# VectorE's first q by k product of a step behind the four value products, with the queries read from PSUM

**Profiler page.** One profiled execution on the slowest core, in us unless ns is written; L12 is line 12 of the kernel. 1 busy time (PEld: TensorE's weight loads), 2 busy tenths in 40 slices (PEclk: granted clock), 3 DMA queues, 4 the chain that ended last, 5 costly groups with the idle time before them and its releaser, 6 DMA issues. The chain is left out here.

```text
span 2359.5 us, 38042 instructions
## 1 busy us (share of the span) xinstructions
PE 2033.9 (86%) x12661; PEld 1233.4 (52%) x12661; DVE 1758.3 (75%) x4621; ACT 1109.8 (47%) x1861; POOL 854.1 (36%) x1366
## 2 busy tenths in 40 slices
PE   3788999999999999998889988898888976786765
PEld 1233555555555555546667666676666754443333
DVE  5777666666666666631379998999989999899883
ACT  0445555555555555554344333443333435555552
POOL 4334444444444444333124433254532422212221
PEclk8799999999999999999999999999999998988887
DMA  6524233322333332100000000100000000000000
GB/s 172 121 51 102 63 71 73 68 66 56 73 74 73 74 73 65 28 2 37 36 37 19 19 1 37 37 19 19 1 37 37 1 1 1 14 14 14 5 14 14
DMA packets 87877, 101.21 MB, mean 43 GB/s; under 512 B 11129, under 2 KB 82433, under 8 KB 83585
## 3 DMA queue, kind: packets, MB, share of 16 engines
q1 hardware_dynamic: 80834, 94.42, 16.3%
q10 hardware_dynamic: 6848, 4.36, 0.7%
HBM read 68.35 MB, written 29.62 MB: 42 GB/s over the span
## 5 line engine op out<-in xcount | busy, mean ns | idle before, releaser
L794 DVE CUSTOM_DVE_ANT_0 scores<-scores,causal 128x512 f32<-128x512 f32 (+3 forms) x1024 | 474.9, 521 | 309.2 <-PE scores L654 307.9
L501 PEld LDWEIGHTS experts_bank<-w,hidden 128*128 128x128 f32 x4096 | 525.0, 194 | 179.4 <-issue 145.0
L501 PE MATMUL experts_bank<-w,hidden 128*128 128x128 f32 x4096 | 555.3, 280 | 10.7 <-ACT hidden L489 10.7
L995 POOL TENSOR_SCALAR_AFFINE_SELECT probs<-probs 128x256 f32<-128x256 f32 (+1 forms) x448 | 192.1, 443 | 528.2 <-ACT probs L909 524.2
L909 ACT ACTIVATE probs<-turned 128x1024 f32<-128x1024 f32 x320 | 326.4, 1020 | 85.1 <-PE turned L674 56.4
L483 PE MATMUL rest_bank<-xe,w 128*128 128x512 f32 x590 | 312.2, 616 | 44.1 <-ACT hidden L489 29.0
L489 ACT ACTIVATE hidden<-rest_bank 128x512 f32<-128x512 f32 x295 | 174.5, 595 | 371.3 <-PE rest_bank L483 202.9
L472 POOL TENSOR_TENSOR xe<-xn_t,mask_all 128x512 f32<-128x512 f32 x128 | 220.1, 1727 | 201.7 <-ACT xn_t L460 132.2
L489 ACT ACTIVATE hidden<-hidden_bank 128x512 f32<-128x512 f32 x217 | 129.4, 596 | 288.5 <-PE hidden_bank L483 161.1
L483 PE MATMUL hidden_bank<-xe,w 128*128 128x512 f32 x434 | 224.8, 600 | 0.0
L1476 PE MATMUL rest_bank<-hidden,w_out 128*128 128x512 f32 x256 | 142.5, 689 | 51.3 <-ACT hidden L1797 51.1
(11 more groups left out here) (255 smaller groups left out, 3038.5 us busy)
## 6 DMA issues: line engine op xcount, KB each, us to landing
mask_all<-mask_scratch SPq DMA_DIRECT2D x32, 1024.0 KB, 5.1
stack_q<-parts_q SPq DMA_DIRECT2D x96, 128.0 KB, 2.5
stack_k<-parts_k SPq DMA_DIRECT2D x96, 128.0 KB, 2.4
q_stack<-stack_q SPq DMA_DIRECT2D x30, 384.0 KB, 5.9
k_stack<-stack_k SPq DMA_DIRECT2D x30, 384.0 KB, 9.3
x<-in_L_attn_batch_dram SPq DMA_DIRECT2D x16, 256.0 KB, 5.0
w<-in_L_ffn_W_dram ACTq DMA_DIRECT2D x16, 256.0 KB, 3.1
out_dram<-x SPq DMA_DIRECT2D x16, 256.0 KB, 2.3
```

Of the source, the lines that this page charges most:

```text
L501: mm = pe.matmul(bank[:, n * P:(n + 1) * P], m.hidden[:, q % 4, n * P:(n + 1) * P], t.w2[:, k, :], start=False, stop=(k == E * F - 1), ski ...
L794: ins = dve.tensor_tensor_reduce(scores, scores, t.causal[:, N - width:N], 1.0, LOWEST, ALU.add, ALU.max, mx[:, w % 2, e, p, qt:qt + 1])
L995: pool.affine_select(out=diagonals, in_=diagonals, compare_op=ALU.is_ge, fill=0.0, base=0, pattern=[[0, heads.stop - heads.start], [1, P]] ...
```

**Starting point.**

| what | value |
|---|---|
| median of 3 runs | 2365.1 us (2361.17 to 2365.99) |
| the profiled execution's own time | 2361.3 us |
| its span | 2359.5 us |
| PE / DVE / ACT / POOL busy | 2033.9 / 1758.3 / 1109.8 / 854.1 us |
| q by k products (L1566) x68 | 146.3 us busy, 42.3 us idle before them |
| their reductions (L1568) x68 | 146.9 us busy, 2.4 us idle |

**Task.**

```python
q, k, v = split_heads(x @ Wq + bq), split_heads(x @ Wk + bk), split_heads(x @ Wv + bv)
attn_logits = einsum('hbsd,hbtd->hbst', q, k) * scale
attn_logits = attn_logits + _cope(q, attn_logits, pos_emb)   # cumulated sigmoid gates, interpolated positions
attn = softmax(attn_logits, axis=-1)
out = einsum('hbst,hbtd->hbsd', attn, v)
x = x + layernorm(out @ Wo + bo)
```

**Modification.** The queries are no longer copied from PSUM to SBUF by ScalarE: VectorE reads them in their bank, and the weight sums go to another bank (m2). The next queries wait until the step's logits are done. The queries of group 0 are computed one step earlier. The bias product of the projection comes before the wait for the mixture. In the last step the last layer's statistics and additions stand later. The inner weights of the last layer are prepared in row 0 and not before it. And the first logits of a step stand behind the four value products and not in front of them. Some lines of the diff that only drop declarations are left out.

```diff
@@ first half @@
+                    if b == 1 and w == 0 and s == 0:
+                        pe.wait_ge(w_later.s_done, 2)
...
+                    if first and w == 3 and s == 2:
+                        w_later.v_inner_weights(dve, h_bank)
...
-                pe.wait_ge(w_later.s_done, 2)
+                pe.wait_ge(w_later.s_done, 1)
...
-                w_later.v_inner_weights(dve, h_bank)
@@ Step @@
-        self.queries = 0 if keys == 2 else attend + 1 if attend is not None and attend < GROUPS - 1 else None
+        self.queries = 0 if keys == 1 else attend + 1 if attend is not None and attend < GROUPS - 1 else None
@@ TensorE @@
         def pe_queries(pe, i):
-            if i > 1:
-                pe.wait_ge(s_wsum_read, i - 1)
+            if i > 0:
+                pe.wait_ge(s_lg, i)
...
         def pe_weight_sums(pe, i):
             pe.wait_ge(s_p, i)
-            pe.wait_ge(s_q_read, min(i + 1, GROUPS))
+            if i > 1:
+                pe.wait_ge(s_m2_read, i - 1)
             for k in range(0, S, SUMMED_BY):
-                mm = pe.matmul(w_bank[:, 0:SUMMED_BY * G * H], t.ident[:, :],
+                mm = pe.matmul(m2[:, 0:SUMMED_BY * G * H], t.ident[:, :],
...
         def pe_spread(pe, i):
-            if i > 1:
-                pe.wait_ge(s_m2_read, i - 1)
...
         def pe_project(pe, i):
-            pe.wait_ge(s_mixed, i)
+            pe.wait_ge(s_inverse_t, i)
             pe.matmul(m2[:, :].rearrange("p (g d) -> p g d", g=G), m.ones_row[:, :],
                       t.b_o[0:1, :].unsqueeze(1).broadcast_to([1, G, D]), start=True, stop=False, skip_group_check=True)
+            pe.wait_ge(s_mixed, i)
@@ VectorE @@
         def v_logits(dve, own, i, j, lo=0, hi=S):
 
             if j == 0:
-                dve.wait_ge(s_q_read, i + 1)
+                dve.wait_ge(s_q, i + 1)
             keys = keys_of(i)[:, lo:hi, 0:D]
-            own(dve.tensor_tensor(prod[:, lo:hi, :], q[:, j, :].unsqueeze(1).broadcast_to([P, hi - lo, D]), keys, ALU.mult))
+            own(dve.tensor_tensor(prod[:, lo:hi, :], w_bank[:, j * P:(j + 1) * P].unsqueeze(1).broadcast_to([P, hi - lo, D]), keys, ALU.mult))
...
@@ v_step @@
-            if attend and finish:
-                if i % R == 0:
-                    dve.wait_ge(s_m1_read, fill_of["high", i + R - 1] + 1)
-                v_logits(dve, own_m, i, 0)
...
-            if BACK in stages_before:
+            if BACK in stages_before and attend:
                 v_last_stats(dve, own_q, stages_before[BACK])
             if finish:
                 dve.wait_ge(s_p, i)
                 v_values(dve, own_q, i, 0)
-                if MIDDLE in stages_before:
+                if MIDDLE in stages_before and attend:
                     v_last_add(dve, stages_before[MIDDLE])
                 v_weight_sums(dve, own_q, i)
                 v_values(dve, own_q, i, 1)
...
             if finish:
                 v_values(dve, own_q, i, 2)
                 v_values(dve, own_q, i, 3)
-                if BACK in stages_before:
+                if BACK in stages_before and attend:
                     v_last_add(dve, stages_before[BACK])
-            if attend and not finish:
-                dve.wait_ge(s_m1_read, fill_of["high", i + R - 1] + 1)
+                if BACK in stages_before and not attend:
+                    v_last_stats(dve, own_q, stages_before[BACK])
+                    v_last_add(dve, stages_before[MIDDLE])
+            if attend:
+                if i % R == 0:
+                    dve.wait_ge(s_m1_read, fill_of["high", i + R - 1] + 1)
                 v_logits(dve, own_m, i, 0, first_key)
...
             if finish:
                 v_mixed_stats(dve, own_q, i)
+            if BACK in stages_before and not attend:
+                v_last_add(dve, stages_before[BACK])
@@ a_step @@
-                if k == 16 and step.queries is not None:
-                    a_queries(act, step.queries)
...
                 if k == SPREAD_AT and finish:
+                    if not attend:
+                        act.wait_ge(s_z_turned, GROUPS - 1)
...
-                if k == 5 and BACK in stages_before:
+                if k == (5 if attend else 9) and BACK in stages_before:
                     a_last_rows(act, stages_before[BACK])
```

More of the change, by code:

```diff
@@ L1312, in experts_and_mixing @@
     s_spread, s_inverse_t = sem("inverse_sums_spread"), sem("inverse_sums_turned")
-    s_q, s_q_read = sem("queries_product"), sem("queries_copied")
+    s_q = sem("queries_product")
     s_mixed, s_x2 = sem("mixture_copied"), sem("x_after_last")
@@ L1338, in experts_and_mixing @@
         kept = sb("kept", [P, R, N])
-        q = sb("q", [P, G, D])
         kinks = sb("kinks", [P, 2 * NPOS, G, H])
@@ L1623, in v_weight_sums @@
             dve.wait_ge(s_wsum, i)
-            dve.tensor_reduce(wsum[:, :], w_bank[:, 0:SUMMED_BY * G * H].rearrange("p (t n) -> p n t", t=SUMMED_BY),
+            dve.tensor_reduce(wsum[:, :], m2[:, 0:SUMMED_BY * G * H].rearrange("p (t n) -> p n t", t=SUMMED_BY),
                               AX.X, ALU.add).then_inc(s_wsum_read, 1)
@@ L1767, in a_kept_rows @@
             act.activation(kept[:, g % R, :], m1[:, :], ACT.Copy, bias=1.0).then_inc(s_m1_read, 1)
-        def a_queries(act, i):
-            await_(act, passed["scalar"], s_q, i + 1)
-            act.activation(q[:, :, :], w_bank[:, :].rearrange("p (g d) -> p g d", g=G), ACT.Copy).then_inc(s_q_read, 1)
         def a_kink_heights(act, i, j):
```

**Predicted.** The prediction took VectorE to bound the second half and summed its idle time: 19 - 8 - 2 - 1 + 2 = 10 us slower, so 2375 us, range 2358 to 2389.

**After the run.** New time over old: 0.9953, so close to no change.

| | median | lowest to highest |
|---|---|---|
| before | 2364.34 us | 2361.17 to 2365.99 |
| changed | 2353.03 us | 2350.39 to 2355.27 |

The ratio is 0.9953, 95% interval 0.9936 to 0.9971: the change made the kernel 0.47% faster, about 11 us. The forecast was 10 us slower.

What follows compares the result with a forecast made beforehand.

Steps and rivals of the forecast that it cites:

- The moved product costs steps 1 to 10 about 19 us: Ten expert steps: with the first logits pair behind the values, VectorE idles before the weight sums, about 19 us slower.
- the three steps without an experts' sum in front: Among the ten expert steps: claimed to lose 4.6 - 1.3 = 3.3 us each from the moved pair.
- the other seven: Expert steps with an experts' sum in front: claimed to lose 4.6 - 1.3 - 2.0 = 1.3 us each.
- the mixture's wait: VectorE's wait at the mixture, 12.7 us in all: the moved pair was to hide it, 1.3 us a step.
- The experts' addition: VectorE's wait at the experts' addition, 29.8 us, about 15 in the steps: the moved pair was to hide it there.
- Reading the queries from PSUM costs about 2 us: VectorE reading the queries from PSUM: claimed to make the kernel about 2 us slower.
- Steps 11 to 15 come out even: The five later steps: claimed to neither gain nor lose time from the moved pair.
- The early queries give 8 us: First query product, preparing steps: logits run during VectorE's 32.03 us wait, so the sums come perhaps 8 us sooner.
- The start gives about 1 us: Start of the kernel: claimed to be shortened by about 1 us.
- The last step gives 2 us: Last step: claimed about 2 us shorter, with the bias product early and last-layer statistics out of the way.
- The strongest way to the other side: Steps: if TensorE brings the weight sums forward, they lose nothing and the kernel ends at 2353 us; faster given 0.22.

**Why the prediction was wrong.**

The prediction said 10 us slower; the kernel became 11 us faster, by the ratio of 0.9953. **The main cause: reading the queries from PSUM frees GpSimd, the first queries of group 0 no longer hold up VectorE, and the inner weights no longer hold up the first scores. Together these give some 29 us, and the moved product takes 20.6 us of them back.** Of the 21 us between the forecast and the outcome the queries in PSUM make some 13 (forecast as a cost of 2 us, measured as a gain of 11.3) and the start some 6. Each part by its own run:

| part | run | worth |
|---|---|---|
| queries of group 0 one step earlier | done alone in the kernel before: 2351.5 us, ratio 0.9954 | -10.9 us |
| inner weights prepared in row 0 | done alone: 2356.5 us, ratio 0.9969 | -7.3 us |
| queries read in PSUM | undone in the changed kernel: 2362.8 us, ratio 1.0001 for 0.9953 | -11.3 us |
| first product behind the values | undone in the changed kernel: 2331.2 us, ratio 0.9866 for 0.9953 | +20.6 us |
| last step reordered | not tried alone; from the two traces | -2.5 us |

They add up to -11.4 us; measured were -11.1 (0.47% of 2364.3). By the intervals of the ratios each of the first four is uncertain by some 3 to 6 us, so that the sum comes out this closely is luck.

**The moved product costs steps 1 to 10 about 19 us: right in the sum, and only in part in its terms.** The argument was that the weight sums hang on ScalarE's exponential, its held-back ReLUs and TensorE's expert products, so that VectorE would only wait for them if its first logits pair were taken from in front. VectorE's idle time before the sums rose from 2.1 to 31.0 us, and with the pair put back steps 1 to 10 took 711.3 us instead of 734.5. In the three steps without an experts' sum in front (1, 5 and 9) 9.9 us were forecast, and the traces show 9.9. In the other seven 9.1 us were forecast and the traces show 10.2, but by other terms. The moved pair was to hide 1.3 us of the mixture's wait in each of them, and there was none before: 4.2 of its 12.7 us lay in steps 1, 5 and 9, the rest behind step 10. And in steps 4 and 8 VectorE waited 9.1 us more for the experts' statistics, which the forecast did not have. The experts' addition went as foreseen: the 14.5 us that it had held VectorE up in the steps are gone.

**Reading the queries from PSUM costs about 2 us: this is the step that failed.** It stood in the sum as a bare cost, with no row behind it, and no run shows such a cost: VectorE's product of 128 x 2048 numbers took 2275 ns in the mean before and 2279 after. The effect was on another engine, which the sum left out. GpSimd's first instruction after the mixed statistics, the first of four that make a shift and an inverse root of them, runs beside the product. With both inputs of the product in SBUF it took 2.07 us and ended with VectorE's product; with the queries in PSUM it took 0.24 us. In steps 11 to 15 this root lies on the chain that ends in VectorE: root, ScalarE's scaling, the copy of the last layer's result behind it, TensorE's transposes, VectorE's statistics. VectorE waited 3.17 us there before and 1.35 after, and 3.18 us again when the queries were copied. In steps 1 to 10, where VectorE does not wait for this chain, the queries in PSUM won nothing clear: 734.5 us, and 735.7 with the copy. The Trainium skill says on the page "SBUF — State Buffer", section "Who interferes with whom", that a VectorE instruction with two inputs in SBUF contends with a GpSimd instruction that reads SBUF, and that one with at most one SBUF input does not, outside the 2-port performance modes. By that rule GpSimd should stand still under the one product and not under the other, and the trace agrees (2.07 and 0.24 us). The profile before had shown it: 2.07 us for 128 x 4 numbers, where the next instruction of like size took 0.23.

**Steps 11 to 15 come out even: they won 10.0 us (354.0 to 344.1).** For the moved product the estimate held: with it put back these steps took 343.6 us. What it left out is the 1.8 us a step of the chain over GpSimd: with the queries copied the five steps took 353.2 us.

**The early queries give 8 us: right in mechanism, somewhat small.** From the third key group's statistics to step 0's logits the traces show 9.3 us less in the changed kernel and 9.4 with this part alone; the times of this part alone say 10.9 (8.0 to 13.7). VectorE's 32.03 us of idle time became 21.4 for the keys, and its logits ended just ahead of the experts' sum (0.72 us of idle time).

**The start gives about 1 us: too small.** Alone the late inner weights are worth 7.3 us (4.0 to 10.4). The first scores, at 47.08 us, had waited for the last of VectorE's preparations (5.82 us, ended by the bias that began at 46.86 us). The prediction had no row for its 1 us. Without the preparations in front the scores ran at 43.61 us in the changed kernel and at 42.30 us with this part alone, 3.5 and 4.8 us sooner, and row 0 took VectorE's work without giving that back.

**The last step gives 2 us: right by the traces**, 53.7 us for 56.2, and 54.1 with the queries copied; from step 15's shift to the mixture it took 14.5 us for 16.9. That this comes from the last layer's statistics, which now stand behind the values, and from the earlier bias product is argued, and no run shows it alone.

**The strongest way to the other side** named 2353 us, which is the time measured, if TensorE brought the weight sums forward. That did not happen: in step 5 they ended 8.0 us after the shift, 7.1 before. The number was met by chance; the prediction's own terms without the 19 us give 2356.

**What to carry to other kernels.**

Before an independent piece of work is moved away from a place, see which wait it hides there; here 4.6 us of logits hid the round trip over ScalarE and TensorE to the weight sums, and the later waits that they hide instead were shorter. A bundle of changes is worth timing in parts: this one hides a loss of 20.6 us in a net gain of 11, and without the moved product the kernel takes 2331.2 us. When an operand moves between SBUF and PSUM, look at the other engines too: here a tiny GpSimd instruction that ended with VectorE's product beside it, after 2.07 us, was standing still. Freeing it won 1.8 us a step where VectorE waited for the chain behind it, and nothing clear where it did not.

**What was not expected of the hardware.**

A VectorE product of 128 x 2048 float32 numbers is as fast with one input in PSUM as with both in SBUF (2279 and 2275 ns in the mean). With both in SBUF it holds up a GpSimd instruction that starts under it until it ends itself, and the profile counts the stop as GpSimd's busy time. GpSimd's first instruction on the mixed statistics took 2.07 us in all 15 steps before, 0.24 in the changed kernel, and 2.07 again when the queries were copied. Another one, a power of 128 x 4 numbers, took 2.83, 1.04 and 2.83 us in all six steps that have it under the product. GpSimd's first instruction on the experts' statistics, which meets a value product with both inputs in SBUF in either kernel, stayed at 2.07 and 2.09 us; in the preparing steps, where VectorE has no such product, it took 0.24.

GpSimd's total busy time is not a measure of this alone. The same 1366 instructions were busy 854.1 us before, 793.7 after the change and 828.7 with the queries copied again, but 844.0 and 840.7 us in the two kernels that kept the copy and had one other part of the change each. Of the 60 us that it fell, 27 belong to the first and 11 to the second of these instructions. Most of the others went with the new order and not with the queries: the expert products on GpSimd took 128.0 us before, 114.2 after and 112.2 with the queries copied.
